# TensorE's order in the two update stages of a graph network, with the attribute matmul over 128 rows instead of 16

### Which function is being tuned?

```python
for l in range(3):
    m_in = concatenate([x[dst], x[src], edge_attr], axis=1)   # 64 + 64 + 16 columns
    m = relu(m_in @ msg_w[l] + msg_b[l])
    agg = segment_sum(m, dst)
    x = relu(concatenate([x, agg], axis=1) @ upd_w[l] + upd_b[l])
```

### Which lines change?

The tile AT of the edge attributes gets 128 partitions. VectorE sets all of it to zero once at the start of a stage, and the load of each step writes the first 16 rows. The attribute matmul multiplies 128 rows of weights (rows 16 to 127 of We are zero from the start of the kernel) with 128 rows of AT. The order of TensorE's calls in a step n changes from attr(n-1) for both halves, state(n), flips(n), msg(n-1), agg(n), backs(n-1) for both halves, to state(n), flips(n), msg(n-1), agg(n), and then backs(n-1) and attr(n) in turn for each half. The load queue waits once for the zeros.

```diff
-                    AT = sbt("AT", [EDGE_DIM, 2, SUP])
+                    AT = sbt("AT", [P, 2, SUP])
...
-                            sp.dma_start(AT[:, s, :], sup(attrT, place(n))).then_inc(S["attr"][s], 16)
+                            sp.dma_start(AT[0:EDGE_DIM, s, :], sup(attrT, place(n))).then_inc(S["attr"][s], 16)
...
                     tot_load(0, 0)
+                    hold(sp, (S["carry_ok"], 1 + CREDIT))
                     front_loads(0, 0)
...
-                        nc.tensor.matmul(psG[h][:], We[0:EDGE_DIM, layer + 1, :], AT[:, s, cols(h)], start=True, stop=False)
+                        nc.tensor.matmul(psG[h][:], We[:, layer + 1, :], AT[:, s, cols(h)], start=True, stop=False)
...
                         if update:
-                            if rear:
-                                for i in range(2):
-                                    attr_mm(n - 1, so, ko, i)
                             if front:
                                 for i in range(2):
                                     state_mm(n, s, k, i)
...
-                            if rear:
-                                for i in range(2):
+                            for i in range(2):
+                                if rear:
                                     backs(n - 1, so, i)
+                                if front:
+                                    attr_mm(n, s, k, i)
...
+                    if update:
+                        nc.vector.memset(AT[:], 0.0)
                     nc.vector.memset(AG[low, 1, first_cols], 0.0).then_inc(S["carry_ok"], 1)
```

### What did one profiled run look like?

The page is one execution under the profiler, slowest core; times in us unless marked ns, Lnnn a source line. Parts: engine busy times, 40 slices in busy tenths (PEclk is TensorE's granted clock), DMA queues, the critical chain, the costliest instruction groups (busy, mean ns, idle before and its releaser), DMA issues. The chain is left out here.

```text
span 11637.9 us, 163519 instructions
## 1 busy us (share of the span) xinstructions
PE 7229.2 (62%) x25019; PEld 4237.8 (36%) x25019; DVE 6229.5 (54%) x9658; ACT 3958.1 (34%) x7639; POOL 7838.0 (67%) x7615
## 2 busy tenths in 40 slices
PE   6711124456676767676666767635779989776444
PEld 3311112234354545444444544423434434332222
DVE  7811138878744444454444445445764434456887
ACT  1100012245433333333333333313543333465554
POOL 5767778756576767676676767676656656554555
PEclk9955556677776767676676767656877777898666
DMA  3333347778622222222222222336766666675222
GB/s 63 59 73 60 60 92 217 215 213 234 175 76 70 78 70 76 71 76 71 72 76 70 77 71 76 82 92 160 213 190 191 188 180 192 197 229 178 99 91 78
DMA packets 1054018, 1411.16 MB, mean 121 GB/s; under 512 B 430669, under 2 KB 677819, under 8 KB 1053560
## 3 DMA queue, kind: packets, MB, share of 16 engines
q1 hardware_dynamic: 636280, 950.37, 27.8%
q0 software_dynamic: 243264, 233.94, 10.8%
q10 hardware_dynamic: 174400, 226.15, 5.8%
HBM read 879.18 MB, written 536.54 MB: 122 GB/s over the span
## 5 line engine op out<-in xcount | busy, mean ns | idle before, releaser
L832 POOL DMA_INDIRECT G<-tab,I x3600 | 3463.8, 962 | 1367.5 <-issue 1077.2
L865 DVE TENSOR_TENSOR_SCAN ST<-K,ST,psT 64x512 f32<-64x512 bf16 x900 | 1144.2, 1271 | 559.2 <-PE psT L914 503.6
L914 PE MATMUL psT<-ident,M 128*64 128x128 f32 x3600 | 778.5, 375 | 862.0 <-issue 777.3
L1218 POOL DMA_INDIRECT G<-tab,idx_src_gl x800 | 972.5, 1216 | 374.7 <-issue 248.9
L1617 POOL DMA_INDIRECT G<-tab,idx_src_gf x800 | 789.3, 987 | 550.6 <-PE psT L1627 238.8
L914 PEld LDWEIGHTS psT<-ident,M 128*64 128x64 f32 x3600 | 514.5, 151 | 1099.5 <-issue 1007.6
L1228 POOL DMA_INDIRECT out_y<-SR,IO x400 | 545.3, 1363 | 412.1 <-issue 364.9
L847 DVE TENSOR_TENSOR M<-G,a_src 128x256 f32<-128x256 f32 x900 | 358.4, 425 | 858.2 <-DMA G<-tab,I 844.5
L1804 DVE TENSOR_TENSOR_SCAN ST<-KW,ST,psG 64x512 f32<-64x512 bf16 (+1 forms) x300 | 384.7, 1282 | 803.7 <-ACT psG L1731 755.8
L921 PE MATMUL psB<-ident,ST 64*128 64x64 f32 x3600 | 637.9, 311 | 56.6 <-issue 56.6
L921 PEld LDWEIGHTS psB<-ident,ST 64*128 64x128 f32 x3600 | 498.5, 210 | 437.2 <-issue 437.2
(11 more groups left out here) (261 smaller groups left out, 16944.0 us busy)
## 6 DMA issues: line engine op xcount, KB each, us to landing
tab<-SR ACTq DMA_DIRECT2D x550, 256.0 KB
X<-state_X SPq DMA_DIRECT2D x200, 512.0 KB, 6.6
TOT<-totT SPq DMA_DIRECT2D x300, 256.0 KB, 5.0
state_X<-XO SPq DMA_DIRECT2D x150, 512.0 KB
K<-maskF SPq DMA_DIRECT2D x450, 128.0 KB, 2.9
G<-tab,I POOLq DMA_INDIRECT x3600
tab<-SR SPq DMA_DIRECT2D x200, 256.0 KB
XS<-state_X SPq DMA_DIRECT2D x100, 512.0 KB, 6.9
```

The lines of the kernel that those rows point to most:

```text
L832: nc.gpsimd.indirect_dma_start(out=G[:, u, q, :], out_offset=None, in_=tin[:, :], in_offset=bass.IndirectOffsetOnAxis(ap=I[:, u, q:q + 1], ...
L865: nc.vector.tensor_tensor_scan(out=ST[:, u, h * HALF:(h + 1) * HALF], data0=K[:, u, h * HALF:(h + 1) * HALF], data1=psT[h][0:D, :], initia ...
L914: last = nc.tensor.transpose(psT[h][0:D, :].rearrange("f (p j) -> f j p", j=QJ)[:, j, :], M[:, h * QJ + j, :], ident[:])
L1218: nc.gpsimd.indirect_dma_start(out=G[:, u, q, D:P], out_offset=None, in_=tab[tab_in][:, :], in_offset=bass.IndirectOffsetOnAxis(ap=idx_all ...
```

### How long did it take before?

| what | us or share |
|---|---|
| median of three runs | 11635.17 |
| the profiled execution's own time | 11639.63 |
| its span | 11637.9 |
| TensorE matmuls busy | 7229.2 (62%) |
| VectorE busy | 6229.5 (54%) |
| ScalarE busy | 3958.1 (34%) |
| GpSimd busy | 7838.0 (67%) |
| first update stage, from 8670 us to 9325 us | 655 |
| second update stage, from 9325 us to 9980 us | 655 |
| attend stage, from 9980 us to 10660 us | 680 |

### What was predicted before the run?

The prediction took the limit to move from TensorE to GpSimd's gathers, 10.4 us a step: about 540 us a stage instead of 655, two stages giving 230 us back, so 11410 us, with 11365 to 11520 us 8 times in 10.

### What happened to the run time?

Faster: a run takes 1.5% less time than it did.

The changed kernel takes 11461.98 us (median, 11460.63 to 11464.84) against 11635.14 us: a ratio of 0.985, with a 95% interval of 0.9833 to 0.9867. The two profiled spans differ by 11637.9 - 11460.5 = 177.4 us.

A forecast was written before the change was run, and what follows sets the result against it.

The forecast's parts named there:

- Low rows cost the clock, and the next step pays: Update stages: backs and 16-row attr slow the state matmuls behind them; with filled rows the clock goes from 0.76 to near 0.95.
- A matmul over 128 rows costs no more than over 16: Attribute matmul: 128 rows stream the same 512 columns, 1.98 us against 1.88 us for four.
- TensorE's work falls to at most 9.1 us a step: Updates: TensorE's work is at most 599 x 0.76 / 50 = 9.1 us, against a step of 13.1 us.
- GpSimd takes over as the limit: Updates: eight gathers of 1.008 us plus 0.30 us issue set 10.4 us a step; most of 102 us flip wait goes.
- A stage of 540 us: Each update: about 540 us instead of 655, with some 20 us for filling and draining; two stages give 230 us back.
- The order, next to the rows, removes the stretch of low rows: Updates: filling attr's rows and putting it between the two backs leaves no stretch where little of the array works.
- The larger memset costs 2 us a stage: Zeroing of the larger AT tile: about 2 us a stage, an estimate.
- DMA share near 0.73: Updates: DMA share rises from 0.60 to about 0.73, near what attend bears.
- The other way out: Updates: clock stays 0.76, denser gathers and loads collide, stages grow some 20 us each, to 11675 us; chance of slower 0.04.

### Why was the prediction nearly right?

**The main cause, as measured.** The 16-row attribute matmul cost TensorE its clock, and TensorE was the limit of the two updates. With the 128 rows alone, in the old order, the granted clock of the first update rose from 0.76 to 0.92 and the kernel took 0.9845 of the time before; the whole change gave 0.985. The change cut 173 us, from 11635 to 11462 us. The prediction was 11410 us, 225 us less, with a range up to 11520 us.

**Low rows cost the clock, and the next step pays: right.** The prediction read this from state matmuls of 1077 ns beside agg matmuls of 597 ns of the same shape. After the change the state matmuls average 599 ns, four in 1.88 us, as at the high clock before. The added rows hold only zeros; that they lie in the matmul is enough. The clock was forecast near 0.95, after the attend stage, and came out at 0.93 and 0.94. That stage has neither the 16-row matmuls nor the flips back over 64 rows, so the comparison didn't separate the two. The runs do in part: with the flips back kept, filled rows gave 0.92 to 0.94, and 0.96 with one gather fewer in each step, so beside filled rows the flips back cost no clock that was seen. Whether the 16-row matmul would cost it without the flips back was not tried. The Trainium skill, "TensorE: Matmul & The Clock Gate", section "What's actually happening", says that the clock gate is set by how busy TensorE has recently been. The trace agrees only in part: before the change TensorE was busy for 599 of 655 us, and its clock was still 0.76, so being busy was not enough to hold it here.

**A matmul over 128 rows costs no more than over 16: right.** At the high clock both have a shortest duration of about 590 ns (587 ns before, 592 ns after).

**TensorE's work falls to at most 9.1 us a step: a little low, without consequence.** The prediction took busy time times clock over steps, 599 x 0.76 / 50. That is the work at full clock and so the least, not the most; at the forecast clock of 0.95 it would be 9.6 us. In the changed kernel TensorE was busy for 481.75 and 472.53 us, 9.6 and 9.5 us a step. That is still below the 10.4 us of eight gathers, so the limit moved as forecast. With seven gathers a step instead of eight it was busy for 9.2 and 9.1 us a step at 0.96, and one step measured 9.07 us.

**GpSimd takes over as the limit: right.** The gathers' wait for TensorE's flips fell from 102 to 2.7 us in the first update, and one gather less in each step from the third on took 155 us off the two stages.

**A stage of 540 us: mis-sized, and the step that failed.** The term was 50 steps of 10.4 us and 20 us for filling and draining. The stages took 571.0 and 566.3 us. The stream of 400 gathers, from its first to its last, lasted 537.1 and 537.9 us and not 520: each stage has three stalls, of 3.7 to 5.5 us, in which GpSimd waits for nothing that the profile shows, about 150 us apart; above the usual 0.30 us they make 13.5 and 12.0 us. Shorter ones (2.25 to 3.1 us) stood at the same places of these stages in the kernel before. And from the last gather of a stage to the first of the next passed 33.9 and 28.4 us, not 20. The profile before already had the latter: of the gathers of its second update it lists 38.3 us of idle time until the barrier ended (L143), before the first of them.

```profile
L1617 POOL DMA_INDIRECT G<-tab,idx_src_gl x400 | 397.9, 995 | 254.9 <-issue 118.6 <-PE psT L1627 98.1 <-POOLq L143 38.3
```

The longer stream and the longer gaps between the stages come to 57 us. That is the whole difference between the 1137.3 us measured and the 1080 us forecast for the two stages.

**The order, next to the rows, removes the stretch of low rows: its share was not seen.** The change also moves the attribute matmul between the two flips back. The prediction gave this no worth of its own. With 16 rows and the new order alone the kernel took 0.9892 of the time before (126.6 us less) at a clock of only 0.79. About 0.7 of the 1.2 us that a step lost is the wait before the second flip back, in which the attribute matmul of the first half now runs; most of the rest is that matmul running more often at the high clock. The two parts don't add up: the order alone gives 1.1%, the rows alone 1.55%, both together 1.5%. With the order alone TensorE still sets the step (busy for 96% of the stage); with the rows alone the gathers already do, and there is nothing left for the order to win. Beside the filled rows the order brings nothing that was measured, though the rows alone leave 0.7 us a step of that wait in TensorE.

**The larger memset costs 2 us a stage: its length right, its cost not seen.** It lasted 1.77 us, at the start of a stage beside the first gathers, which don't wait for it.

**DMA share near 0.73: right.** It came out at 0.71 and 0.70. The other way out, that the clock stays low and the denser gathers and loads collide, to 11675 us, didn't come: even at a share of 0.82, with seven gathers a step, the stages got shorter.

### What carries over to other kernels?

When the same shape of matmul is slow at one place of a loop and fast at another, look at what runs just ahead of the slow place: matmuls over few rows can cost the clock even while TensorE is busy for 96% of a stage. Zeros in the empty rows cost almost nothing here: a matmul at the high clock took 592 ns at least instead of 587 ns. Forecast the gain only down to the next engine's stream, and size that stream from first to last instruction of a stage, with its stalls and its two ends, not from the mean of one instruction. Two repairs of the same limit are worth less than their sum once another engine sets the step; here they were worth the larger one.

### What did the hardware show that was not expected?

- A TensorE that is busy for 96% of a stage (the new order with 16 rows) runs at a granted clock of 0.79, and one that is busy for 85% of it (481.75 of 566 us, 128 rows) at 0.93. With 64 rows the clock was 0.91.
- GpSimd's stream of gathers stalls at regular distances with nothing to wait for in the profile. A line of the changed kernel's timeline shows one: the gather before it ended at 8967.1 us.

```profile
8966.12 0.98 POOL L1618 DMA_INDIRECT G<-tab,idx_src_gf  x1 [0.30 <-issue]
...
8971.23 0.94 POOL L1618 DMA_INDIRECT G<-tab,idx_src_gf  x1 [4.13 <-issue]
```

  The place in the program decides where they come, not the time: in all five traces of kernels with eight gathers a step, the kernel before included, a longer gap stands before the 114th, 226th and 338th gather of both updates (1.7 to 5.7 us), however long the stage. With seven gathers a step the two stalls of a stage are again 112 gathers apart, though that is 16 steps there and not 14. Why they grew from 2.25 us in the denser stages is open, and so is their cause. The Trainium skill, "Runtime: NRT & Kernel Launch", section "Instruction fetch mechanics", says that an engine streams its instructions in blocks by DMA, with the cost at a block's border mostly hidden; whether these stalls are such borders no run here shows.
